# A four-layer graph network: edge coefficients on TensorE, stored edge scores, bf16 one-hots

## The diff under test

- Source-ordered records get the four coefficients of an edge in layer 0's pass: VectorE makes a bf16 one-hot of the 50 kinds, TensorE turns it (two chunks at a time) and multiplies it by a table of comps times alpha, ScalarE copies the result out and stores it into the last four words of each record. In that pass `expand_x` comes ahead of the next group's transposes, `take_rows` ahead of `turn_back`. Layer 2 reads its coefficients from the staged record, and `edge_coefs` is gone.
- Layer 1's first pass computes the finished score of an edge (destination score picked by a bf16 product with the score split in three bf16 pieces, added to the source score, leaky relu) and stores it beside the row; the store comes after it. Its second pass picks only the maximum, in the same way, and subtracts.
- In layer 1's second pass the one-hots are made and transposed in bf16, ScalarE casts them to float32 for the sums, and the steps have other leads.
- The 28 stores that fill the rows by destination are paced by the progress of the first scatter pass. GpSimd clears part of the relation sums early.

Runs of removed lines are cut to their first; they stand in the functions above.

```diff
+        rel_late = region[:, BUCKETS * FEAT:late]
+        rel_ahead = region[:, late:LAYERS]
...
+        kind16 = region[:, kind_at:kind_at + RING * GROUP * RELS // 2].bitcast(BF16).rearrange(
+            "p (q u r) -> p q u r", q=RING, u=GROUP)
...
+        FILL_PACE = NAT_GROUPS // RING * 4 // 5 // ROW_FILLS
...
+                        elif ps is p1a:
+                            if q == 0:
+                                sp.wait_ge(s_gathered[q], 64 * i)
+                                sp.wait_ge(ps.hot, when(i, q, -3))
+                            else:
+                                sp.wait_ge(ps.hot, when(i, q, -2 if q == RING - 1 else -3))
+                                sp.wait_ge(s_gathered[q], 64 * i)
...
+                if c0:
+                    act.wait_ge(s_nscat[0], 64 * (c0 // FILL_CHUNKS * FILL_PACE))
...
-            def copy_hotT(ps, scale=1.0, bias=0.0):
...
+            def plain_hotT(i, q):
+                act.wait_ge(p1a.turned, when(i, q, 5))
+                act.wait_ge(s_score, when(i, q, 1))
+                act.activation(plain16[:, q % 2].rearrange("p u n -> p (u n)"), turned16[q % 2], ACT.Copy
+                               ).then_inc(s_plain, 1)
+            def absent_hotT(i, q):
+                act.wait_ge(p1a.weighted, 8 * i + (2 * q + 2))
+                act.activation(hotT[:, q % 2].rearrange("p u n -> p (u n)"), turned16[q % 2], ACT.Copy,
+                               scale=ABSENT, bias=-ABSENT).then_inc(p1a.hotT, 1)
+            def cast_hot(i, q):
+                act.wait_ge(p1b.hot, when(i, q, 1))
+                act.wait_ge(p1b.summed, when(i, q, 1))
+                act.activation(hot[:, q], flat16[:, q], ACT.Copy).then_inc(s_cast, 1)
...
-                act.activation(hotT[:, q % 2].rearrange("p u n -> p (u n)"), turned16[q % 2], ACT.Copy
-                               ).then_inc(p0.hotT, 1)
+                act.activation(hotT[:, q % 2].rearrange("p u n -> p (u n)"), turned16[q % 2], ACT.Copy)
+                act.activation(kindT[:, q % 2], turned_kind[q % 2], ACT.Copy).then_inc(p0.hotT, 1)
             def take_rows(i, q):
                 act.wait_ge(p0.summed, when(i, q, 3))
                 if not (isinstance(i, int) and i == 0):
                     act.wait_ge(s_rscat[q], 64 * i)
-                act.activation(G[:, q, :, 0:FEAT], banks[q % 2].rearrange("p (u f) -> p u f", u=GROUP), ACT.Copy
+                act.activation(G[:, q, :, 0:FEAT], banks[q % 2].rearrange("p (u f) -> p u f", u=GROUP), ACT.Copy)
+                act.wait_ge(s_cstored[q % 2], 32 * i + (16 * (q // 2) + 16))
+                act.activation(coefs[:, q % 2].rearrange("p u b -> p (u b)"), banks[2 + q % 2][:, 0:GROUP * BASES], ACT.Copy
                                ).then_inc(s_rows, 1)
-            pipeline(act, [(turn_back, 1), (take_rows, 0)])
+            def store_coefs(i, q):
+                act.wait_ge(s_rows, when(i, q, 3))
+                act.dma_start(recS_dram.rearrange("(p c) k -> p c k", p=P)[:, ds(16 * i + 4 * q, 4), SREC - BASES:SREC],
+                              coefs[:, q % 2]).then_inc(s_cstored[q % 2], 16)
+            pipeline(act, [(take_rows, 0), (turn_back, 1), (store_coefs, 0)])
             feed(n0, [X, acc])
             take_root(TILES)
             feed(n1a, [X])
             def store_rows(i, q):
-                act.wait_ge(s_gathered[q], p1a.gathered(i))
+                act.wait_ge(s_edge, 12 * i + (3 * q + 3))
                 act.dma_start(xp_edges[:, ds(16 * i + 4 * q, 4), :], G[:, q]).then_inc(s_rows_stored[q], 16)
-            pipeline(act, [(store_rows, 1), (copy_hotT(p1a, ABSENT, -ABSENT), 2)])
+            pipeline(act, [(plain_hotT, 2), (absent_hotT, 2), (store_rows, 0)])
...
-            pipeline(act, [(copy_hotT(p1b), 3), (exponentials, 2)])
+            pipeline(act, [(copy_hotT, 3), (exponentials, 2), (cast_hot, 3)])
...
-                act.wait_ge(s_coef, 12 * i + (3 * q + 3))
                 for u in range(GROUP):
                     act.wait_ge(p2.used, 16 * i + (4 * q + u + 5))
                     for b in range(BASES - 1):
                         ins = act.activation(wide[:, u, b, :], hot[:, q, u, :], ACT.Copy,
-                                             scale=coefs[:, q, u, b:b + 1])
+                                             scale=stS[:, q, u, 4 + b:5 + b])
...
-                        if ps is p1a:
-                            ins = pe.transpose(turned16[q % 2][:, u * P:(u + 1) * P], hot16[:, q, u, :], ident16)
-                        else:
-                            ins = pe.transpose(banks[4 + q % 2][:, u * P:(u + 1) * P], hot[:, q, u, :], ident)
+                        ins = pe.transpose(turned16[q % 2][:, u * P:(u + 1) * P],
+                                           (hot16 if ps is p1a else flat16)[:, q, u, :], ident16)
                     ins.then_inc(ps.turned, 1)
                 return f
+            tiles_ahead = {}
+            def pick_pieces(i, q, side, done, ahead):
+                if q % ahead == 0:
+                    _, tiles_ahead[done] = nc.values_load_multi_w_load_instructions(
+                        mapD[0:1, ds(8 * i + 2 * q, PAIRS_OF_GROUP * ahead)], engines=[mybir.EngineType.PE], min_val=0,
+                        max_val=BUCKETS - 1, skip_runtime_bounds_check_because="the maps hold tiles")
+                tiles = tiles_ahead[done][q % ahead * PAIRS_OF_GROUP:]
+                for u in range(GROUP):
+                    ins = pe.matmul(banks[6 + q % 2][:, PIECES * u:PIECES * (u + 1)], plain16[:, q % 2, u, :],
+                                    att3[:, ds(tiles[u // PAIR], 1), side].rearrange("p t k h -> p (t k h)"),
+                                    start=True, stop=True)
+                ins.then_inc(done, 1)
             def turn_src(i, q):
                 pe.wait_ge(p0.hot, when(i, q, 1))
                 pe.wait_ge(p0.hotT, when(i, q, 1))
                 for u in range(GROUP):
-                    ins = pe.transpose(turned16[q % 2][:, u * P:(u + 1) * P], hot16[:, q, u, :], ident16)
+                    pe.transpose(turned16[q % 2][:, u * P:(u + 1) * P], hot16[:, q, u, :], ident16)
+                for j in range(PAIRS_OF_GROUP):
+                    ins = pe.transpose(turned_kind[q % 2][:, j * P:(j + 1) * P],
+                                       kind16[:, q, PAIR * j:PAIR * (j + 1), :].rearrange("p u r -> p (u r)"), ident16)
                 ins.then_inc(p0.turned, 1)
             def expand_x(i, q):
                 pe.wait_ge(p0.hotT, when(i, q, 3))
                 pe.wait_ge(s_rows, when(i, q, 1))
+                for j in range(PAIRS_OF_GROUP):
+                    pe.matmul(banks[2 + q % 2][:, j * PAIR * BASES:(j + 1) * PAIR * BASES],
+                              kindT[:, q % 2, j * P:(j + 1) * P], kind_table[0:KINDS, :], start=True, stop=True)
                 tiles = load_tiles(mapS, i, q)
                 for u in range(GROUP):
                     ins = pe.matmul(banks[q % 2][:, u * P:(u + 1) * P], hotT[:, q % 2, u, :],
                                     X[:, ds(tiles[u // PAIR], 1), :], start=True, stop=True)
                 ins.then_inc(p0.summed, 1)
             pe.wait_ge(s_x, 32)
-            pipeline(pe, [(turn_src, 1), (expand_x, 0)])
+            pipeline(pe, [(expand_x, 0), (turn_src, 1)])
...
-            pipeline(pe, [(turn_hot(p1a), 2), (spread_scores, 0)])
+            def score_dst(i, q):
+                pe.wait_ge(s_plain, when(i, q, 3))
+                if not (isinstance(i, int) and i == 0 and q < 2):
+                    pe.wait_ge(s_edge, 12 * i + (3 * q - 5))
+                pick_pieces(i, q, 0, s_score, RING)
+            pipeline(pe, [(turn_hot(p1a), 2), (score_dst, 0), (spread_scores, 0)])
             def score_edges(i, q):
                 pe.wait_ge(p1b.hotT, when(i, q, 3))
                 pe.wait_ge(p1b.used, when(i, q, 1))
-                tiles = load_tiles(mapD, i, q)
...
+                pick_pieces(i, q, 1, p1b.spread, 2)
             pe.wait_ge(s_selfexp, 2)
-            pipeline(pe, [(score_edges, 2), (turn_hot(p1b), 3), (scatter_hot(p1b, ROW, p1b.weighted), 1)])
+            pipeline(pe, [(score_edges, 2), (scatter_hot(p1b, ROW, p1b.weighted), 0), (turn_hot(p1b), 4)])
...
-            def edge_coefs(i, q):
...
+            def hot_and_kind(i, q):
+                dve.wait_ge(p0.turned, when(i, q, 1))
+                dve.wait_ge(s_staged[q], p0.staged(i))
+                dve.tensor_tensor(kind16[:, q], iota[:, 0:RELS].unsqueeze(1).to_broadcast([P, GROUP, RELS]),
+                                  stS[:, q, :, KIND:KIND + 1].to_broadcast([P, GROUP, RELS]), ALU.is_equal)
+                dve.tensor_tensor(hot16[:, q], iota4, stS[:, q, :, 1:2].to_broadcast([P, GROUP, P]), ALU.is_equal
+                                  ).then_inc(p0.hot, 1)
             def add_degrees(i, q):
                 tiles = load_tiles(mapS, i, q)
...
                     dve.wait_ge(s_degadd, 8 * i + (2 * q + j + 2))
```

(94 more changed lines are left out.)

44 lines of the change are left out of this document (11 added, 33 removed).

## The computation

```python
# x: (6250,128); src, dst, edge_type: (206250,); edge_attr: (206250,2)
# layer 0: mean of neighbours
mean = segment_sum(x[src], dst) / max(count(dst), 1)
y = concat(x, mean) @ W.T + b
# layer 1: attention with 4 heads of 32
xp = x @ W_src.T
a_src, a_dst = sum(xp * att_src), sum(xp * att_dst)          # per node and head
e = leaky_relu(a_src[src] + a_dst[dst], 0.2)
ex = exp(e - segment_max(e, dst)[dst])
y = segment_sum(ex / s[dst] * xp[src], dst) + x @ W_res.T + bias   # then batch norm over nodes
# layer 2: relations (50 kinds, 4 bases); out at src, rows read at dst
c = comps[edge_type] * alpha[edge_type]                       # 4 coefficients an edge
msg = einsum('ebd,bdf->ef', c[:, :, None] * x[dst][:, None, :], bases) * norm[src, dst]
y = segment_sum(msg, src)
# layer 3: edge MLP with batch norm over edges
h = relu(batchnorm(concat(x[src], x[dst], edge_attr) @ W1 + b1))
y = segment_sum(h @ W2 + b2, src) / (count(src) + 1) + x
# after each layer: x = layernorm(x + y)
```

## The kernel as it stood

| pass | stretch read (us) | groups in it | us a group | PE busy | DVE busy | ACT busy | POOL busy | granted clock |
|---|---|---|---|---|---|---|---|---|
| layer 0, expand and scatter | 3000 to 3500 | 99 | 5.07 | 264.38 | 176.93 | 117.64 | 379.71 | 0.50 |
| layer 1, first pass | 6500 to 7000 | 99 | 5.05 | 402.24 | 362.73 | 59.13 | 379.57 | 0.99 |
| layer 1, second pass | 8000 to 8500 | 166 | 3.01 | 404.07 | 371.99 | 116.26 | 0 | 1.00 |
| layer 2, relation sums | 10000 to 10500 | 87.5 | 5.71 | 372.15 | 478.20 | 316.15 | 393.62 | 0.90 |

### Profiler output for the unedited kernel

How to read it: one execution, slowest core, us unless ns; L and a number is a source line. 1 busy time by engine, 2 the same in 40 slices (tenths; PEclk the granted TensorE clock), 3 DMA queues, 4 the chain that set the end, 5 groups by cost and what they waited for, 6 DMA issues and landing times. The chain is left out here.

```text
span 14972.9 us, 239987 instructions
## 1 busy us (share of the span) xinstructions
PE 9329.5 (62%) x54568; PEld 7106.7 (47%) x54569; DVE 8766.1 (59%) x22591; ACT 3417.1 (23%) x9097; POOL 8502.9 (57%) x8473
## 2 busy tenths in 40 slices
PE   4660003555556768888878875777777677777665
PEld 2330002444445557777767763444444444444454
DVE  7771002333336767777767768999999422222598
ACT  2000001222220021111112223666666322222000
POOL 2777777777771047777710004777777477777200
PEclk7665555555559989999999997999998999999997
DMA  8000001111116634444454431111123233333553
GB/s 331 19 7 16 7 7 40 56 56 56 56 56 154 160 71 108 108 108 108 108 82 90 91 73 38 49 49 49 49 49 46 64 106 105 105 105 105 120 148 95
DMA packets 1531990, 1216.28 MB, mean 81 GB/s; under 512 B 840374, under 2 KB 1223724, under 8 KB 1527340
## 3 DMA queue, kind: packets, MB, share of 16 engines
q0 software_dynamic: 270720, 462.07, 13.4%
q1 hardware_dynamic: 1131836, 407.74, 12.3%
q10 hardware_dynamic: 129392, 345.99, 6.1%
HBM read 723.23 MB, written 484.31 MB: 81 GB/s over the span
## 5 line engine op out<-in xcount | busy, mean ns | idle before, releaser
L636 POOL DMA_INDIRECT gathered<-y_table,staged_src x1712 | 1929.3, 1127 | 2069.1 <-DMA staged_src<-rec_by_src 1546.0
L636 POOL DMA_INDIRECT gathered<-xp_table,staged_dst x1712 | 1643.9, 960 | 1405.5 <-issue 1284.0
L655 POOL DMA_INDIRECT gathered<-q_table,staged_rounds x1712 | 1679.6, 981 | 715.9 <-issue 601.2
L607 POOL DMA_INDIRECT rec_by_src<-staged_nat x1612 | 1589.9, 986 | 757.5 <-issue 472.0
L1231 DVE TENSOR_TENSOR hot<-iota,staged_src 128x512 bf16<-128x512 f32 (+1 forms) x856 | 589.6, 689 | 2401.6 <-DMA staged_src<-rec_by_src 2401.6
L617 POOL DMA_INDIRECT rows_by_dst<-gathered,staged_src x1712 | 1652.2, 965 | 532.8 <-issue 473.6
L988 PE MATMUL bank<-wide,gathered 128*128 128x384 f32 x3424 | 1470.5, 557 | 737.8 <-DVE sq L1487 611.1
L953 PE MATMUL bank<-ident,gathered 128*128 128x128 f32 x13696 | 1654.9, 280 | 427.0 <-DMA gathered<-xp_table,staged_dst 417.2
L953 PEld LDWEIGHTS bank<-ident,gathered 128*128 128x128 f32 x13696 | 1576.3, 192 | 496.0 <-issue 435.8
L787 ACT ACTIVATE wide<-hot,coefs 128x128 f32<-128x128 f32 x5136 | 1548.6, 387 | 958.3 <-DVE coefs L1271 898.3
L1374 DVE CUSTOM_DVE_ANT_0 wide<-bank,hotT 128x256 f32<-128x256 f32 x3424 | 1248.1, 421 | 588.5 <-PE bank L953 348.9
(11 more groups left out here) (270 smaller groups left out, 17060.1 us busy)
## 6 DMA issues: line engine op xcount, KB each, us to landing
xp_edges<-gathered ACTq DMA_DIRECT2D x428, 264.0 KB
gathered<-xp_edges SPq DMA_DIRECT2D x428, 264.0 KB, 2.8
region<-rows_by_dst SPq DMA_DIRECT2D x428, 262.0 KB, 3.1
rows_by_dst<-region ACTq DMA_DIRECT2D x28, 3930.0 KB, 97.0
hidden<-wide ACTq DMA_DIRECT2D x428, 256.0 KB, 2.1
wide<-hidden SPq DMA_DIRECT2D x216, 256.0 KB, 2.8
gathered<-hidden SPq DMA_DIRECT2D x212, 256.0 KB, 3.1
rows_by_dst<-gathered,staged_src POOLq DMA_INDIRECT x1712, 2.3
```

Source lines behind the costliest of these rows:

```text
L607: pool.indirect_dma_start(out=recS_dram, out_offset=offset(stN[:, q, u, SREC:NREC].bitcast(I32)), in_=stN[:, q, u, 0:SREC], in_offset=None ...
L636: pool.indirect_dma_start(out=G[:, q, u, 0:width], out_offset=None, in_=table, in_offset=offset(st[:, q, u, 0:1].bitcast(I32))).then_inc(s ...
L655: pool.indirect_dma_start(out=G[:, q, u, 0:FEAT], out_offset=None, in_=q_table, in_offset=offset(stM[:, h, q, u, 0:1].bitcast(I32))).then_ ...
```

## Forecast, written ahead of the run

The prediction took the kernel as a row of passes over 428 groups of edges, each with its own limit. Terms of -270, -200, -90, -10 (shorter clearing), 0 and +50 us summed to -520, so 14,450 us, range 14,300 to 14,620.

## Measured

Run time went down by 1.8%.

The kernel after took 14,699.11 us (median of four runs, 14,686.94 to 14,702.78), the kernel before 14,968.65 us beside it: ratio 0.9819, 95% interval 0.9802 to 0.9836, so 1.8% faster. The profiled execution took 14,702.78 us, its span 14,701.0 us. Forecast were 14,450 us, range 14,300 to 14,620.

A forecast was written before the change was run, and what follows sets the result against it.

The forecast's parts named there:

- layer 2: GpSimd's gather issue paces layer 2; without VectorE's coefficient work 5.71 us a group becomes about 5.1, -270 us.
- layer 1's second pass: TensorE's 3.01 us a group falls below 2; VectorE then paces at about 2.1 us plus 0.4, about -200 us.
- The first scatter pass: Source scatters slowed by fills (20 instead of 38 in 50 us): spreading the fills out hides most, -90 us.
- Layer 1's first pass: Three VectorE operations and four products added, some 0.6 us a group, more nearly fill VectorE: +50 us.
- Layer 0's pass: Held by GpSimd's scatters; the added coefficient work fits into idle engines: 0 us.
- The way to the other side: Both passes gaining work leave GpSimd's pace, 0.75 us a group or more each: +640 us, about 15,100 us; slower 0.03.

## Looking back

### Why the prediction was right in direction and wrong in size

Forecast was 14,450 us with 14,300 to 14,620 us; measured were 14,699 us. The side was right, the gain about half: 270 us instead of 520.

GpSimd issues one indirect transfer (a gather or a scatter) for every chunk of 128 edges, 1,712 in each of layer 0's scatter pass, layer 1's first pass and layer 2; a pass walks 428 groups of four chunks.

**The main cause of the measured gain is layer 2.** The prediction said that GpSimd's gathers pace layer 2, at 1,127 ns each while VectorE works out coefficients beside them, and that without that work the step falls from 5.71 to about 5.1 us, -270 us. That was right in kind: the gathers fell to 1,002 ns and the layer by 222 us, 213 us of it GpSimd's busy time. The prediction did not say how VectorE's work lengthens a gather; it took the shorter time from another pass. What lengthens a gather was shown by two kernels that differ in one input: with a VectorE operation of 1.22 us added that has both inputs in SBUF the gathers rose to 1,055 ns and the layer by about 80 us; with one of 1.22 us that reads one input from PSUM they stayed at 1,002 ns. In the traces of before and after it is a matter of when a gather begins. Before, the 424 that begin while VectorE multiplies for the coefficients, a product of 1.62 us with both inputs in SBUF, last 1,634 ns on average; gathers that begin in none of VectorE's operations of this kind last 944 ns and at most 961. The time by which gathers are held beyond those 944 ns is 314 us in all before and 99 us after, a difference of 215 against the 213 us measured. The size was off by some 50 us: the two operations of this kind that stay in each group, the one-hot and its scaled copy, held gathers for 99 us, where those beside the product had held them for 21, and the step ended at 5.22 us.

The Trainium skill, "SBUF — State Buffer", section "Who interferes with whom", states that a VectorE instruction with two SBUF inputs contends with a GpSimd instruction that reads SBUF, and one with at most one SBUF input outside the two-port modes does not. Both runs agree, 1,055 against 1,002 ns, with an added operation that has two inputs in SBUF and with one that has a single one there.

**The step that failed is layer 1's second pass, -200 us forecast, nothing gained.** The prediction had TensorE fall below 2 us a group and VectorE set the pace at 2.1 us of work plus 0.4 of loads and hand-overs. VectorE did set the pace, but at 3.06 us, no less than the 3.01 us of before, with an idle hole of 0.77 us ahead of its sums. The changed order put the edge arguments, two short operations of which the second waits for the first, directly ahead of the sums, which begin with a load of tile numbers into registers; before, that load was covered by two operations of 0.69 us. With the steps put back into that order, and nothing else changed, the hole closed, a step took 2.65 us and the pass 1,123 us instead of 1,305: 182 us, most of the 200 that were missing. That the order makes the hole is shown by this. That the load fills most of it is read from the trace: the load lasts 503 ns and begins as the operation ahead of the hole ends, while before it lasted 506 ns and ran while VectorE worked. The other 0.27 us of the hole are not separated. Even in this order the step is longer than the forecast 2.5 us, since the weighting waits 0.3 us for ScalarE's exponentials.

The Trainium skill, "Perfetto Trace Analysis", section "DVE / Act Engine Instruction (TENSOR_ADD, Activation, etc)", states that the sequencer pushes an instruction into a wait queue and is then ready for the next. The trace of before agrees: the load of 506 ns ran while VectorE worked on the two operations of 0.69 us ahead of the sums. How far the sequencer can run ahead no run here shows.

**The granted clock was a suspect and is cleared.** In layer 1's second pass it fell from 1.00 (2.4 GHz) to a mean of 0.65, a mixture of 2.4 and 1.2 GHz with the lower most of the time, after TensorE's work had shrunk from 20 to 16 products a group, and its float32 products went from 276 to 400 ns. With products added on TensorE that nobody reads the clock stood at 1.00 and the float32 products took 289 ns, yet the pass took 1,306 us, and the whole hole ahead of VectorE's sums stayed. TensorE's speed was not what the pass waited for.

**The first scatter pass was right.** It scatters the edge records while 28 stores of 3.9 MB fill another table. The prediction gave -90 us for stores that are spread out and no longer come in one block. The pass lost 93 us, with 38 instead of 20 scatters in 50 us; with the stores in one block again it took 2,190.5 us instead of 2,095.7. The scatters also began 11 us sooner.

**Layer 1's first pass: +50 us forecast, -3 measured.** The prediction had VectorE's row nearly full by three more operations and charged for it. The extra work was sized well (0.68 us a group against 0.6), but it fitted: VectorE is busy 86% of the time and GpSimd's gathers still pace the pass. Filling an engine nearly up was taken for a cost, and was none.

**Layer 0's pass: 0 forecast, +51 us measured.** The prediction had the coefficients fit into idle engines. The mean of a scatter rose from 965 to 992 ns, which times 1,712 is 46 us, and it is the mechanism of layer 2 again: 335 scatters begin during one of VectorE's one-hots and last 1,131 ns on average, where 252 did before and lasted 1,009; all others last 958 on average in both kernels. The prediction had looked for engines with room and not for what VectorE's reads do to GpSimd. The new one-hot of the kinds is the smaller part: without it GpSimd's busy time in the pass fell by only 7 us, as 214 scatters still began during the old one-hot, with a mean of 1,155 ns. Why the old one-hot now meets the scatters at a worse moment, because VectorE's steps stand in another order or because the records arrive at another time, no run separates.

**The way to the other side did not come.** The prediction's strongest rival had the two passes that gain work leave GpSimd's pace, each by 0.75 us a group or more. Layer 1's first pass kept its time (2,191 us after 2,194), and in layer 0's scatter pass GpSimd's idle time went from 533 to 538 us only. On the chip of the experiments the same pass took 2,286 to 2,307 us, with 99 to 127 us of waits for ScalarE's copy of the coefficients instead of 36, so that rival is not empty; how long the kernel before takes in that pass there is not known.

The errors add up: 200 + 50 + 50 us too hopeful in layer 1's second pass, layer 2 and layer 0, less 50 in layer 1's first pass, gives the 250 us between forecast and result. The last of these errors made the forecast better by luck: without it the sum would have been 50 us further off. Two products of the forecast also do not follow from the terms beside them: 5.71 less 5.1 us is 0.61 and not 0.63 us a group, and 3.01 less 2.1 and 0.4 is 0.51 and not 0.46; over 428 groups they shift the sum by 9 us in all.

### What to carry to other kernels

Put a register load behind long operations of its engine rather than behind short ones that wait for each other; moving one line of a step list was worth 182 us here. Where GpSimd issues indirect transfers back to back, take from VectorE first the operations that have both inputs in SBUF, count what the change adds of them, and look in the trace at the transfers that begin during one. When a pass does not speed up and TensorE's clock falls, look for another engine's full row before blaming the clock.

### What the runs showed of the hardware

- Of two equal VectorE operations (1,220 and 1,217 ns, 128x1024 float32), the one with both inputs in SBUF lengthened GpSimd's indirect gathers from 1,002 to 1,055 ns, the one with an input in PSUM not at all.
- Only a transfer that begins during such an operation is held. Before the change, 424 of layer 2's gathers begin during a product of 1.62 us and take 1,634 ns on average; those that begin during no operation with two inputs in SBUF take 944 ns and at most 961, also when such an operation starts while they are under way.
- A load of two tile numbers into VectorE's registers takes 503 to 516 ns. Behind two queued operations of 0.69 us it left no hole in VectorE's row; behind a short operation that waits for the one before it, it left a hole of 0.69 to 0.78 us.
- A lower TensorE clock can be free: at a mean granted clock of 0.65 and at 1.00 the pass took 1,304.6 and 1,306.3 us.
- Stores of 3.9 MB that share the DMA engines with indirect scatters left them at 38 in 50 us, the rate without stores, when they were paced eight groups apart; 28 in one block brought the rate down to 20.
